# A state-space stage reordered from rows with two phases into slots that each hold projections, products and output projection

### What is the reference?

```python
# 16 sequences of 256 tokens, 512 channels, float32
def step(h, inp):                                   # Mamba scan, 16 heads of 64, state of 64
    dA_t, dt_t, B_t, x_t, C_t = inp
    h = h * dA_t[:, :, None, None] + jnp.einsum('bh,bn,bhp->bhpn', dt_t, B_t, x_t)
    return (h, jnp.einsum('bhpn,bn->bhp', h, C_t))

def attn(x, ...):
    z, xBC, dt = split(x @ W_in.T)                  # 1024, 1152 and 16 columns
    dt = jax.nn.softplus(dt + dt_bias)
    xBC = silu(causal_conv4(xBC))                   # depthwise, 4 taps
    dA = jnp.exp(dt * -jnp.exp(A_log))
    y = scan(step) + D * xh
    y = y * silu(z)
    y = y * rsqrt(mean(y * y) + 1e-5) * norm_w
    return y @ W_out.T

x = x + attn(layernorm(x), ...)                     # the stage that the diff touches
x = x + long_conv(ctx, ctx, layernorm(x), ...)      # untouched
x = x + experts(layernorm(x), ...)                  # untouched: 8 routed experts, top 2
```

### What does the change do?

- TensorE: the output projection of row n is cut by k: six matmuls of 512 columns after each projection round, one slot behind the products, into two PSUM banks of their own (`res`), so that the rounds rotate through two banks instead of four. The transposes of x stand in slots 5 and 7, those of the next input inside round 8, the running sums in slot 3 and the masked product in slot 4. There is no second phase.
- ScalarE: four heads' exponentials each in slots 5 and 6, at the row's end, and in slot 0 of the next row. Exp, Ln and Silu alternate accordingly.
- VectorE: convolution, scaling of x, norm and mixing are spread over the slots; the rsqrt steps of a row and its finish stand in slot 0 of the next one.
- GpSimd: the cuts stand in slots 4, 5, 7 and in slot 0 of the next row.
- The step-size columns: high and low parts of the weights lie side by side (`dtw`, 32 columns), so two matmuls for each k and t replace three, and one VectorE addition joins the halves.
- Buffers: `xc` is double, with its ninth tile apart (`xbc`); `yz_hi` and `yz_lo` hold 2 slices instead of 8.

```diff
-        xc = sb("xc", [P, CT, SEQ])
+        xc = [sb(f"xc{u}", [P, KI, SEQ]) for u in range(2)]
+        xbc = sb("xbc", [P, SEQ])
...
+        dtw = sb("dtw", [P, KD, 2 * NH], F32R)
+        dtraw = sb("dtraw", [P, TT, 2 * NH])
...
-        yz_hi = sb("yz_hi", [P, KI, SEQ], F32R)
-        yz_lo = sb("yz_lo", [P, KI, SEQ], F32R)
+        yz_hi = sb("yz_hi", [P, 2, SEQ], F32R)
+        yz_lo = sb("yz_lo", [P, 2, SEQ], F32R)
...
-        ring = [ctx.enter_context(nc.psum_tensor(f"ring{i}", [P, 512], F32)) for i in range(4)]
+        ring = [ctx.enter_context(nc.psum_tensor(f"ring{i}", [P, 512], F32)) for i in range(2)]
+        res = [ctx.enter_context(nc.psum_tensor(f"res{i}", [P, 512], F32)) for i in range(2)]
...
-            row(-1, False, True, True)
-            row(0, True, True, True)
-            with eng.Fori(1, BATCH - 2) as n:
-                row(n, True, True, True)
-            row(BATCH - 2, True, True, False)
-            row(BATCH - 1, True, False, False)
+            row(-1, 1, False, True, True)
+            row(0, 0, True, True, True)
+            row(1, 1, True, True, True)
+            with eng.Fori(1, BATCH // 2 - 1) as it:
+                for u in range(2):
+                    row(2 * it + u, u, True, True, True)
+            row(BATCH - 2, 0, True, True, False)
+            row(BATCH - 1, 1, True, False, False)
...
+            def row(n, u, ssm, ahead, load):
+                for k in range(KI):
+                    if ssm:
                         gate(n, k)
                         low(n, k)
-                if ahead:
-                    for g in range(NH // BCAST):
-                        cut(n + 1, g)
+                        if k == 0:
+                            cut(n, 3)
+                    if ahead and k in (4, 5, 7):
+                        cut(n + 1, {4: 0, 5: 1, 7: 2}[k])
...
-                    nc.scalar.copy(dts[:, 0, :], ring[0][:, SEQ:SEQ + TT * NH])
+                    nc.scalar.copy(dtraw[:].rearrange("p t h -> p (t h)"), ring[0][:, SEQ:SEQ + 2 * TT * NH])
...
                         wait_for(act, g_mm, n)
                     else:
-                        wait_for(act, x_turned, TURNS * n)
-                        wait_for(act, ysum_ready, KI * (n - 1) + c + 1)
-                    nc.scalar.activation(xc[:, c, :], xraw[:, c, DCONV - 1:DCONV - 1 + SEQ], ACT.Identity, bias=convb[:, c:c + 1],
+                        wait_for(act, ysum_ready, KI * (n - 1))
...
-                if k == 0:
-                    wait_for(act, out_mm, TT * n)
+                wait_for(act, out_mm, KI * n + k - 1)
...
+            def row(n, u, ssm, ahead, load):
+                m, v = n + 1, 1 - u
                 for k in range(KI):
                     if not ssm and k in SPLIT_Z:
                         split_in(SPLIT_Z[k])
-                    if ahead and k == 1:
-                        dt_exp(m)
-                    if ahead and k == 2:
-                        dt_log(m)
+                    if not ssm and k == 5:
+                        split_out()
                     if ssm:
                         high(n, k)
                     if ahead:
+                        if k == 3:
+                            take_sums(m)
+                        if k == 0:
+                            take(m, 0)
+                            dt_exp(m)
+                            start_taps(m, v, CT - 1)
+                    if ssm and k == 0:
+                        for h in range(3 * BCAST, NH):
+                            decays(n, h)
+                    if ahead:
+                        if k == 1:
+                            dt_log(m)
+                            take(m, 1)
+                            start_taps(m, v, 0, 1)
+                        if k == 2:
+                            conv_silu(m, v, CT - 1)
+                            take(m, 2)
+                            start_taps(m, v, 2, 3)
+                        if k == 3:
+                            conv_silu(m, v, 0, 1)
+                            take(m, 3)
+                            start_taps(m, v, 4, 5)
                         if k == 4:
-                            take_sums(m)
-                        if k <= XR:
-                            take(m, k)
-                        else:
-                            z_silu(m, k)
-                        if k == 0:
-                            start_taps(m, CT - 1)
-                        if k == 1:
-                            start_taps(m, 0, 1)
-                        if k == 2:
-                            conv_silu(m, CT - 1)
-                        if k == 3:
-                            start_taps(m, 2, 3)
-                            conv_silu(m, 0, 1)
-                        if k == 4:
-                            conv_silu(m, 2, 3)
+                            conv_silu(m, v, 2, 3)
+                            take(m, 4)
+                            start_taps(m, v, 6, 7)
                         if k == 5:
-                            start_taps(m, 4, 5)
+                            conv_silu(m, v, 4, 5)
+                            z_silu(m, 5)
+                            for h in range(BCAST):
+                                decays(m, h)
                         if k == 6:
-                            conv_silu(m, 4, 5)
+                            for h in range(BCAST, 2 * BCAST):
+                                decays(m, h)
+                            conv_silu(m, v, 6, 7)
+                            z_silu(m, 6)
                         if k == 7:
-                            start_taps(m, 6, 7)
+                            z_silu(m, 7)
                 if ahead:
-                    conv_silu(m, 6, 7)
+                    if load:
+                        turn_high(m + 1, 0)
+                        turn_high(m + 1, 1)
                     z_silu(m, ROUNDS - 1)
-                    if not ssm:
-                        split_out()
-                    for h in range(NH):
+                    for h in range(2 * BCAST, 3 * BCAST):
                         decays(m, h)
-                        if load and h in (3, 4):
...
+            def rms_first(n):
                 dve.wait_ge(ss_mm, n + 1)
                 wait_for(dve, fin, TT * n)
-                rsqrt(nc, yrstd[:], yp[0][:, SEQ:SEQ + TT], var[:], square[:], 1.0 / DI, RMS_EPS, rms_step, RSQRT_STEPS * n)
+                nc.vector.tensor_scalar(var[:], yp[0][:, SEQ:SEQ + TT], 1.0 / DI, RMS_EPS, ALU.mult, ALU.add).then_inc(rms_step, 1)
+            def rms_rest(n):
+                rsqrt_from_variance(nc, yrstd[:], var[:], square[:], rms_step, RSQRT_STEPS * n)
...
             def finish(n):
                 dve.wait_ge(xr_loaded, 16 * n + 16)
+                dve.wait_ge(out_mm, KI * n + KI)
                 for t in range(TT):
-                    dve.wait_ge(out_mm, TT * n + t + 1)
-                    nc.vector.scalar_tensor_tensor(xr[:, t, :], ring[2 + t][:], yrstd[:, t:t + 1], xr[:, t, :],
+                    nc.vector.scalar_tensor_tensor(xr[:, t, :], res[t][:], yrstd[:, t:t + 1], xr[:, t, :],
                                                    ALU.mult, ALU.add).then_inc(fin, 1)
...
                 dve.wait_ge(g_mm, n + 1)
-                wait_for(dve, y_mm, NH * n)
+                wait_for(dve, mixed_by, KI * n)
                 nc.vector.tensor_tensor(gmask[:], tp[1][:, 0:SCAN], causal[:], ALU.mult).then_inc(g_ready, 1)
...
-                t, half = i // 2, i % 2
+                half, t = i // 2, i % 2
                 dve.wait_ge(x_turned, TURNS * n + i + 1)
-                if i == 0:
-                    wait_for(dve, y_mm, NH * n)
+                if t == 0:
+                    wait_for(dve, y_mm, NH * (n - 1) + (half + 1) * NH // 2)
                 nc.vector.tensor_tensor(
...
+            def row(n, u, ssm, ahead, load):
+                m, v = n + 1, 1 - u
+                late = ssm and not (isinstance(n, int) and n == 0)
                 for k in range(KI):
                     if ssm:
-                        if k + AHEAD < KI:
-                            mixed(n, k + AHEAD)
-                        add_skip(n, k)
+                        add_skip(n, u, k)
+                    if k == 0 and late:
+                        rms_rest(n - 1)
+                        finish(n - 1)
                     if not ssm and k in SPLIT_Z:
                         split_in(SPLIT_Z[k])
+                    if not ssm and k == 5:
+                        split_out()
                     if ahead:
                         if k == 0:
                             dt(m, 0)
-                            conv(m, 0, (CT - 1,))
                         if k == 1:
                             dt(m, 1)
+                            conv(m, v, 0, (CT - 1,))
                         if k == 2:
                             dt(m, 2)
-                            conv(m, 1, (0, 1))
+                            conv(m, v, 1, (0, 1))
                         if k == 3:
```

(175 more changed lines are left out.)

65 lines of the change are left out of this document (32 added, 33 removed).

### Where does the old version spend its time?

How to read it: one execution, slowest core, us unless ns; L and a number is a source line. 1 busy time by engine, 2 the same in 40 slices (tenths; PEclk the granted TensorE clock), 3 DMA queues, 4 the chain that set the end, 5 groups by cost and what they waited for, 6 DMA issues and landing times. The chain is left out here.

```text
span 1964.9 us, 31691 instructions
## 1 busy us (share of the span) xinstructions
PE 1625.5 (83%) x8848; PEld 1210.4 (62%) x8849; DVE 1181.8 (60%) x2469; ACT 738.3 (38%) x1683; POOL 870.6 (44%) x1061
## 2 busy tenths in 40 slices
PE   4688988899888988889883898988998873899984
PEld 4677877787777877778762454545555873544431
DVE  4666665567666666666653899898899339200000
ACT  3555555555555555645550111111111310222221
POOL 0143233433334233442342687877887000365653
PEclk9789889898898988999896899999999555799997
DMA  4222122221222212221223312121220358244442
GB/s 162 76 87 89 34 85 98 77 98 34 86 87 87 72 59 86 87 87 45 76 87 128 116 53 54 40 54 40 53 54 19 118 203 291 49 75 76 77 75 47
DMA packets 104409, 163.20 MB, mean 83 GB/s; under 512 B 30192, under 2 KB 56816, under 8 KB 104112
## 3 DMA queue, kind: packets, MB, share of 16 engines
q1 hardware_dynamic: 90832, 134.78, 20.7%
q0 software_dynamic: 9376, 19.55, 5.6%
q10 hardware_dynamic: 4160, 8.39, 1.2%
HBM read 125.91 MB, written 35.74 MB: 82 GB/s over the span
## 5 line engine op out<-in xcount | busy, mean ns | idle before, releaser
L1204 PE MATMUL conv_whole<-kv,toep 128*128 128x512 f32 x640 | 353.4, 634 | 47.2 <-DVE prods L1144 47.1
L583 DVE SCALAR_TENSOR_TENSOR xc<-xraw,convw,xc 128x256 f32<-128x256 f32 x432 | 235.4, 602 | 206.0 <-ACT xc L429 204.3
L759 PE MATMUL ring<-xn_hi,win_hi 128*128 128x256 f32 x1088 | 328.2, 302 | 1.4 <-DVE xn_lo L571 1.4
L759 PE MATMUL ring<-xn_lo,win_hi 128*128 128x256 f32 x1088 | 314.6, 289 | 0.0
L759 PE MATMUL ring<-xn_hi,win_lo 128*128 128x256 f32 x1088 | 314.1, 289 | 0.0
L354 POOL TENSOR_TENSOR yz<-ysum,zs 128x256 f32<-128x256 f32 x128 | 94.3, 737 | 491.5 <-DVE ysum L670 491.5
L759 PEld LDWEIGHTS ring<-xn_hi,win_hi 128*128 128x128 f32 x1088 | 214.4, 197 | 21.0 <-issue 16.4
L1206 PEld LDWEIGHTS conv_half<-kv,toep 128*128 128x128 f32 x640 | 124.2, 194 | 158.0 <-issue 158.0
L759 PEld LDWEIGHTS ring<-xn_lo,win_hi 128*128 128x128 f32 x1088 | 215.3, 198 | 0.0
L759 PEld LDWEIGHTS ring<-xn_hi,win_lo 128*128 128x128 f32 x1088 | 214.1, 197 | 0.0
L463 ACT ACTIVATE mix<-mix,cum_neg 128x256 f32<-128x256 f32 (+1 forms) x512 | 182.3, 444 | 0.2
(11 more groups left out here) (243 smaller groups left out, 3355.3 us busy)
## 6 DMA issues: line engine op xcount, KB each, us to landing
mix<-sums SPq DMA_DIRECT2D x64, 768.0 KB, 6.9
xt<-in_x SPq DMA_DIRECT2D x16, 512.0 KB, 3.4
xr<-in_x SPq DMA_DIRECT2D x16, 512.0 KB, 3.4
x<-xr SPq DMA_DIRECT2D x16, 512.0 KB, 2.8
ke<-in_ctx SPq DMA_DIRECT2D x32, 256.0 KB, 3.4
x<-x ACTq DMA_DIRECT2D x4, 2048.0 KB, 20.2
toep<-padded SPq DMA_DIRECT2D x32, 256.0 KB, 3.5
xn<-xn_r SPq DMA_DIRECT2D x32, 256.0 KB, 2.0
```

The costliest lines, as they stand in the source:

```text
L583: nc.vector.scalar_tensor_tensor(xc[:, c, :], xraw[:, c, tap:tap + SEQ], convw[:, c, tap:tap + 1], xc[:, c, :], ALU.mult, ALU.add).then_in ...
L759: mm = nc.tensor.matmul(out, l[a], r[b], start=i == 0, stop=i == len(pairs) - 1)
L1204: nc.tensor.matmul(yw[lb][:], toep[:, u, (lb - mb) * P:(lb - mb + 1) * P], kv[:, u, mb, 0:WB], start=mb == 0, stop=mb == lb)
```

### How long did it take before?

| quantity | value |
|---|---|
| time, median of 3 | 1968.33 us |
| the profiled execution's own time | 1966.57 us |
| its span in the profile | 1964.9 us |
| TensorE (PE) busy | 1625.5 us, 83% |
| VectorE (DVE) busy | 1181.8 us, 60% |
| ScalarE (ACT) busy | 738.3 us, 38% |
| GpSimd (POOL) busy | 870.6 us, 44% |
| granted TensorE clock, mean of the run | 0.886 |

### Did it help?

Faster: a run takes 5.4% less time than it did.

The kernel takes 1863.90 us after the change (median of 4 runs, 1859.48 to 1864.99) against 1967.96 us before (4 runs): 104 us less, ratio 0.9464 with a 95% interval of 0.9445 to 0.9483. The profiled execution took 1863.55 us, its span is 1861.5 us.

The account below looks back on a forecast made before the run. TensorE was taken to bound each row. Idle time, clock and saved matmuls gave 12.6 us a row at best, 9.3 after losses; 140 us over 15 rows plus a few: 1968 - 143 = 1825 us, between 1775 and 1885.

Parts of the forecast that it names:

- TensorE's waits at the row's end set the pace: In each row of the first 1030 us, TensorE bounds the row and stands still only in two second-phase places.
- Both old waits: TensorE's second-phase waits, for the convolution's last Silu and the gated output's low part, get other work: 6.7 us a row.
- Most of 5 us a row back from the clock: Low granted clock around the second-phase waits costs some 5 us a row beyond idle time; most of it returns.
- 0.9 us a row from eight fewer step-size matmuls: On TensorE, eight fewer step-size matmuls in each row give back about 0.9 us.
- A quarter, 3.3 us a row, lost to short new waits: Of 12.6 us a row at best, a quarter goes to two ring banks, the engine chain and ScalarE's function switches.
- 15 equal rows and a few us from the last one: 9.3 us a row over 15 rows gains 140 us; the last row's projection inside its products adds a few.
- The other side, 1985 us, from one badly placed instruction: One instruction too early stalls each slot 1.7 us; eight slots lose 13.6 us, clock low: about 1985 us; slower 0.05.

### Why was the forecast right in its range and 39 us too low?

The forecast was 1825 us (1775 to 1885); the kernel takes 1863.9 us.

- **That TensorE's waits at the row's end set the pace, and that spreading the work removes them: right, and the main cause.** A row fell from 62.4 to 56.5 us, 15 x 5.9 = 89 of the 104 us, and the stage ends 104.5 us earlier. Over six whole rows TensorE's idle time fell from 7.0 to 3.9 us a row and its busy time from 55.1 to 51.6, as the granted clock rose from about 0.92 to 0.97 and more. No single part does it: with the output projection alone woven into the slots, the old kernel took 1924.4 us (45 us of 104), and the changed kernel with the 16 exponentials back in one lump took 1923.6 us. In either half form TensorE waits 2.8 to 3.6 us at each row's start for the first exponentials and what hangs on them, so both parts are needed. A wait costs more than its length: with the lump, a row had 1.6 us more idle time than in the changed kernel and 2.8 us more busy time for the same matmuls, at a granted clock of 0.93 instead of 0.98.
- **Both old waits would vanish, 6.7 us a row: only in part.** The wait for the low part vanished; the other shrank from 4.4 to 1.9 us and now comes from eight exponentials and a table load ahead of the Silus. With the Silus put first the kernel took 1849.3 us.
- **Most of 5 us a row back from the clock: the term that was mis-sized, about twice too high.** About 2.6 us a row came (3.5 us less busy time, less at most 0.9 for the matmuls saved). The estimate counted low clock in which TensorE was idle anyway: at 0.50, from 258 to 264 us, it was busy for 2.57 of 6.00 us. It also put all low clock down to the gaps. The gaps' part is real: when the waits of the old kernel were filled with unused matmuls, it took 1938.9 us instead of 1969.2, 30 us or 2 us a row. That the clock falls behind such gaps is also what the Trainium skill says in "TensorE: Matmul & The Clock Gate", section "Part 1: The HAM clock gate"; the trace shows 0.50 of full speed right behind them. The other part has no gap: in ten rows of the old kernel the clock fell right behind the 24 step-size matmuls of 16 columns, and behind the fused ones it never did.
- **0.9 us a row from eight fewer step-size matmuls: wrong.** With three matmuls for each part again and without VectorE's joining addition the changed kernel took 1854.9 us, 9 us less, although TensorE was then busy for 53.0 us a row instead of 51.6. The step took a saving on TensorE for a saving of time. TensorE now waits for the step sizes, 7.3 us in about ten rows against 1.9; that the one addition more in VectorE's chain is the reason is likely, but not shown apart from the different fit of the slots.
- **A quarter, 3.3 us a row, lost to short new waits: the size fits, the reasons do not.** TensorE is idle for 3.9 us of a row. In ten rows it never waits for one of the two ring banks, and for the chain through the engines only 2.1 us; it waits for the Silus, for the mask and for the step sizes, 36.5 us. Two of these come from VectorE, whose load the forecast took over from the old kernel as 39.5 us a row. It became 45.1 us, since more of its instructions now run beside GpSimd's, which is busy for 25.1 us of a row: the convolution step went from 602 to 688 ns on average and the mixing from 949 to 1087. With GpSimd computing only 32 of 256 columns, which leaves out most of the gate, VectorE was busy for 37.9 us, TensorE for 303.57 of 303.94 us, and the kernel took 1772.9 us. So all the remaining waits go with most of GpSimd's work. That work acts in two ways that no run separates: it lengthens VectorE's instructions, and ScalarE waits for its output. This interference was not among the losses that the forecast named.
- **15 equal rows and a few us from the last one: both off, the other way round.** The first of the fifteen rows gained nothing (66.9 us before, 67.7 after), where 9.3 us were counted. The stage's ends gave 15 us instead of 3. Each of the other fourteen rows gained 6.4 us instead of 9.3, 41 us too little in all, and 2.4 of these 2.9 us a row are the clock's. Together these make the 39 us.
- **The other side, 1985 us, from one badly placed instruction:** it did not happen. The misplaced work that there is (the exponentials ahead of the Silus, the mask behind the convolution) costs 1 to 2 us once a row, not in each slot.

### What carries over to other kernels?

When a phase with waits is spread into a steady pipeline, price the neighbours at their durations side by side: look for the longest and shortest duration of one and the same VectorE instruction (467 to 992 ns for the convolution step in the kernel before) and ask how much more of its time will overlap with GpSimd. A saving on the busiest engine that is paid for by one more instruction in a dependent chain elsewhere is to be measured alone; here it cost 9 us. A lump of work on an engine that is busy 60% of the time can still be what everything waits for: its place matters, not its share. And read the granted clock beside the idle time, with what TensorE did right before it fell: here a wait cost more through the clock than by its length.

### What did the runs show of the hardware?

The low clock comes twice in a row of the kernel before, and only once behind idle time. Stretches of one row:

```profile
254.00:258.00 4.00, 0.93 (x3) 0.49 (x3) 2.08 (x3) 2.19 (x5) 3.10 (x6) 0.97 0.29 123
258.00:264.00 6.00, 2.57 (x9) 2.19 (x10) 4.30 (x7) 3.39 (x7) 4.21 (x6) 0.50 0.00 0
266.00:281.00 15.00, 15.00 (x95) 12.64 (x93) 11.42 (x24) 9.79 (x27) 0.72 (x1) 1.00 0.21 70
282.00:285.00 3.00, 3.00 (x17) 2.80 (x14) 2.85 (x7) 0.75 (x2) 0.23 (x1) 0.50 0.00 0
286.00:315.00 29.00, 29.00 (x239) 25.74 (x239) 17.79 (x49) 15.67 (x36) 12.40 (x18) 1.00 0.30 100
```

TensorE idles for most of 254 to 261 us and runs at 0.50 until 264; that was expected. From 282 to 285 us the clock is 0.50 again, after 15 us at 1.00 without any idle time. Those 3 us of busy time at 1.2 GHz cost another 1.5 us, an estimate from the two clocks. What TensorE did right before is a run of 24 step-size matmuls of 16 columns; the first and the last of them:

```profile
278.50 0.17 PE L759 MATMUL ring<-win_hi,xn_hi 128*128 128x16 f32 x1
...
280.99 0.26 PE L759 MATMUL ring<-win_hi,xn_lo 128*128 128x16 f32 x1
```

The two go together in every run. Between 60 and 940 us the clock falls right behind these 24 matmuls ten times in the kernel before, nine times with its waits filled, eleven times with the output projection woven in alone, and eight times in the changed kernel with three matmuls again. In the changed kernel and in the three others with the fused columns it falls only with 1.4 us or more of idle time just before it. Fusing them was meant to save 0.9 us of matmuls; it also took away these falls. Why they come in some rows and not in others stays open.

The same VectorE instruction on 256 columns took 469 ns at best and 989 at most in the changed kernel; the mean moved with GpSimd's load alone, from 507 to 688 ns.
